# One mask matmul for both diagonal blocks of a second-query-tile attention unit

**Profiler page.** How to read it: one execution, slowest core, us unless ns; L and a number is a source line. 1 busy time by engine, 2 the same in 40 slices (tenths; PEclk the granted TensorE clock), 3 DMA queues, 4 the chain that set the end, 5 groups by cost and what they waited for, 6 DMA issues and landing times. The chain is left out here.

```text
span 2878.6 us, 45268 instructions
## 1 busy us (share of the span) xinstructions
PE 2667.2 (93%) x15112; PEld 2351.8 (82%) x15112; DVE 1489.2 (52%) x2818; ACT 1230.7 (43%) x3142; POOL 758.6 (26%) x770
## 2 busy tenths in 40 slices
PE   6999999999985888888869999999999999999998
PEld 5888888888974888878858888888888888888887
DVE  5777778777756999999942112221122221122211
ACT  4666666666644666666543222222222222222222
POOL 2423333233315766777500000000073000000000
PEclk9999999999977989998979999999999999999999
DMA  6564655646533444444344011111032111011100
GB/s 135 80 102 84 96 95 87 109 79 101 88 64 88 118 117 118 130 124 124 96 160 154 8 51 58 58 58 58 0 131 88 59 58 43 16 58 58 58 15 15
DMA packets 129902, 233.00 MB, mean 81 GB/s; under 512 B 12312, under 2 KB 20792, under 8 KB 129824
## 3 DMA queue, kind: packets, MB, share of 16 engines
q1 hardware_dynamic: 125104, 223.12, 32.3%
q0 software_dynamic: 2560, 8.39, 0.9%
q10 hardware_dynamic: 2160, 0.53, 0.1%
HBM read 131.18 MB, written 50.50 MB: 63 GB/s over the span
## 5 line engine op out<-in xcount | busy, mean ns | idle before, releaser
L1401 DVE TENSOR_TENSOR h_lo<-hid,h_hi 128x512 fp32r<-128x512 f32 x256 | 183.0, 715 | 1075.3 <-ACT h_hi L1339 1075.3
L1335 ACT ACTIVATE hid<-moe_bank,b_cols 128x512 f32<-128x512 f32 x256 | 176.6, 690 | 1021.1 <-PE moe_bank L747 1021.1
L745 PE MATMUL moe_bank<-z_hi,w_hi 128*128 128x512 f32 x1024 | 399.5, 390 | 2.7 <-DVE w_lo L1387 2.7
L746 PE MATMUL moe_bank<-z_lo,w_hi 128*128 128x512 f32 x1024 | 399.3, 390 | 0.0
L747 PE MATMUL moe_bank<-z_hi,w_lo 128*128 128x512 f32 x1024 | 399.1, 390 | 0.0
L745 PE MATMUL moe_bank<-w_hi,h_hi 128*128 128x512 f32 x1024 | 398.5, 389 | 0.1
L747 PE MATMUL moe_bank<-w_hi,h_lo 128*128 128x512 f32 x1024 | 398.4, 389 | 0.0
L746 PE MATMUL moe_bank<-w_lo,h_hi 128*128 128x512 f32 x1024 | 398.4, 389 | 0.0
L745 PE MATMUL conv_bank<-kv_hi,taps_hi 128*128 128x320 f32 (+1 forms) x640 | 220.1, 344 | 89.3 <-DVE terms L1017 88.4
L333 ACT ACTIVATE probs<-attn_bank,neg_max 128x128 f32<-128x128 f32 (+1 forms) x512 | 209.7, 420 | 65.0 <-DVE neg_max L446 64.6
L745 PEld LDWEIGHTS moe_bank<-z_hi,w_hi 128*128 128x128 f32 x1024 | 192.8, 188 | 43.1 <-issue 2.8
(11 more groups left out here) (184 smaller groups left out, 5874.9 us busy)
## 6 DMA issues: line engine op xcount, KB each, us to landing
q_stack<-r_hi SPq DMA_DIRECT2D x64, 256.0 KB, 5.6
k_stack<-r_hi SPq DMA_DIRECT2D x64, 256.0 KB, 5.9
z_hi<-zT_d SPq DMA_DIRECT2D x16, 1024.0 KB, 7.5
z_lo<-zT_d SPq DMA_DIRECT2D x16, 1024.0 KB, 9.4
x_rows<-x_d SPq DMA_DIRECT2D x16, 1024.0 KB, 8.3
x_in<-in_x SPq DMA_DIRECT2D x16, 512.0 KB, 4.5
q_stack<-r_lo SPq DMA_DIRECT2D x32, 256.0 KB, 7.0
k_stack<-r_lo SPq DMA_DIRECT2D x32, 256.0 KB, 7.3
```

What stands on the lines that cost most here:

```text
L745: pe.matmul(out, lhs[0], rhs[0], start=first, stop=False)
L746: pe.matmul(out, lhs[0], rhs[1], start=False, stop=False)
L1335: act.activation(hid[:, j % 2, :], h_bank[j % 4][:], ACT.Gelu_apprx_tanh, bias=b1_cols[:, e, j:j + 1]).then_inc(h_bank_free, 1)
L1401: dve.tensor_tensor(h_lo[:, j % 2, :], hid[:, j % 2, :], h_hi[:, j % 2, :].bitcast(F32), ALU.subtract).then_inc(h_low, 1)
```

**Old kernel.**

| | before |
|---|---|
| median time of 3 runs | 2879.09 us |
| span of the profiled execution | 2878.6 us (its own time is not listed apart from the three runs) |
| PE (TensorE matmul) busy, whole span | 2667.2 us, 93% |
| PE / DVE / ACT / POOL busy in the stretch 360 to 460 us | 94.85 / 77.29 / 61.17 / 36.03 us |
| granted TensorE clock in that stretch | 0.97 of full speed |
| PE instructions | 15112 |
| L554 score matmuls, whole kernel | 512, 54.3 to 849.7 us |

**Reference program.**

```python
q, k, v = (to_heads(q), to_heads(k), to_heads(v))
q = _rope(q)
k = _rope(k)
scale = 1.0 / jnp.sqrt(jnp.float32(HD))
att = jnp.einsum('bhqd,bhkd->bhqk', q, k) * scale
causal = jnp.tril(jnp.ones((t, t), dtype=bool))
att = jnp.where(causal, att, -jnp.inf)
att = jax.nn.softmax(att, axis=-1)
y = jnp.einsum('bhqk,bhkd->bhqd', att, v)
```

**Change tried.** In a unit of the second query tile the order of matmuls was: scores of head 0 (256 columns), mask on its last 128 columns, scores of head 1 (256 columns), mask on its last 128 columns. Now it is: scores of head 0, scores of head 1, and one mask matmul of 256 columns that writes columns 128 to 255 and 384 to 511 of the bank through a strided view; the mask is read twice through a view of stride 0. The first score matmul alone carries `start`. Units of the first query tile are as they were. There are 8 changed units in a batch, 128 in the kernel.

```diff
                 for j, r in enumerate(heads):
                     ins = pe.matmul(out[:, j * nk:(j + 1) * nk], q_stack[b.parity][0:96, place(g, r), qt * P:(qt + 1) * P],
-                                    k_stack[b.parity][0:96, place(g, r), 0:nk], start=not masked, stop=masked and j == nh - 1)
-                    if not masked:
-                        ins = pe.matmul(out[:, (j + 1) * nk - P:(j + 1) * nk], ident_b[:], mask_b[:], start=False, stop=True)
+                                    k_stack[b.parity][0:96, place(g, r), 0:nk], start=not masked and j == 0,
+                                    stop=masked and j == nh - 1)
+                if not masked:
+                    diagonal = view(out[:], nk - P, [[nk, nh], [1, P]])
+                    ins = pe.matmul(diagonal, ident_b[:], view(mask_b[:], 0, [[0, nh], [1, P]]), start=False, stop=True)
                 ins.then_inc(scores_done, 1)
```

**Outcome.** New time over old: 1.0039, so close to no change.

The changed kernel takes 2889.23 us (median of 5 runs, 2888.89 to 2896.88) against 2879.09 us before (5 runs, 2878.96 to 2883.64): a ratio of 1.0039, with a 95% interval of 1.0027 to 1.0051. It is about 10 us slower, where 9 us faster was forecast. The profiled execution took 2889.64 us, its span is 2887.9 us.

What follows compares the result with a forecast made beforehand. TensorE was taken to set attention's pace, busy 94.85 of 100 us. About 0.08 us for each of 128 units gave about 10 us, less a tenth about 9: 2870 us predicted, range 2864 to 2877.5 us.

Steps and rivals of the forecast that it cites:

- What TensorE's queue saves: Attention, second-query-tile units: 0.04 to 0.09 us less per unit, at 0.08 us and 128 units about 10 us.
- The low end of the sum: Attention, first score's end to last mask's end after the change: put at 0.23 us, in place of 0.32.
- What attention keeps of it: Attention: slots ending on the wait for exponentials give part back; a tenth taken off, about 9 us, 0.3%, left.
- Nothing behind attention changes: Stages after attention, experts included: claimed to stay as they were, so no time was added or taken off there.
- The way to a slower kernel that was named: Attention: strided mask write, or mask right behind a same-block score matmul, stalls TensorE 0.15 us a unit; near 2889 us.

**Why the prediction was wrong.**

The change made the kernel 10 us slower, where 9 us faster was forecast. The main cause is that it moved the code of the experts' loop, far behind attention, to a place from which the loop is loaded anew in each round: 10.0 us. And in attention nearly nothing arrived of the 9 us. The steps one by one; a slot is the stretch of TensorE's queue that begins with the scores of one unit, followed by the transposes of the exponentials of the unit before.

**What TensorE's queue saves: right.** The forecast was 0.04 to 0.09 us for each second-query-tile unit, 0.08 by the likeliest case, since the second score matmul no longer has to wait for weights behind a mask too short to hide them. In the changed kernel the two score matmuls and the one mask, in the timeline of TensorE:

```profile
420.99 0.48 PE L554 MATMUL attn_bank<-k_stack,q_stack 96*128 96x256 f32 x2
421.31 0.28 PE L559 MATMUL attn_bank<-mask_b,ident_b 128*128 128x256 bf16 x1
421.43 0.60 PE L566 MATMUL attn_bank<-ident,probs 128*128 128x128 f32 x4
```

From the start of the first score matmul to the end of the mask that is 421.59 - 420.99 = 0.60 us. In the kernel before such a unit takes 0.68 (411.82 - 411.14). Over nine batches and all eight changed units of each the means are 0.609 and 0.682 us, 0.073 less, which makes 9.4 us for 128 units. (The low end of the sum was added up wrong: 0.11 + 0.11 is 0.22 us, not 0.23, so the saving could have been up to 0.10; nothing hung on it.) The strided write of the mask stalls nothing.

**What attention keeps of it: wrong, by nearly all.** The step was "I take off a tenth": of 10 us, 9 would remain. Attention ended 0.6 us earlier in the two traces, which is less than traces of the old order differ among themselves (their last score matmul starts at 849.7, 846.4 and 849.9 us, that of the new order at 849.1 and 848.5). With the loop of the experts put back in place by 64 small matmuls the change is worth nothing that 10 runs can see: 2882.21 us beside 2881.37 (1.0007, 0.9996 to 1.0018). The clock hides no gain of 9 us: the kernel before with 128 small matmuls added behind attention, which was granted the same clock there as the changed one (0.97 from 102 to 760 us and 0.79 from 760 to 872 in both), has its last score matmul at 849.9 us, about 1 us behind the two with the new order. The waits of TensorE in the changed kernel, 102 to 760 us, against 30.1 us before:

```profile
PE attn_bank L566 <- ACT probs L333: 34.8, 37, 2.7
```

The means over nine batches, worked out from the starts and ends in the two traces, show where a batch of 50.82 us, now 50.77, takes back 8 x 0.073 us:

| slots | before, us | changed, us |
|---|---|---|
| 1, 2, 7: from the last mask's end to the transposes' start | 0.453, -0.163, 0.350 | 0.531, -0.093, 0.427 |
| 4, 8, 10, 11: length of the slot | 2.210, 4.645, 4.575, 4.570 | 2.127, 4.558, 4.506, 4.511 |
| 5: from the last mask's end to the transposes' start | 1.757 | 2.027 |
| 5: length of the slot | 7.91 | 8.15 |

In slots 1, 2 and 7 of the changed kernel the transposes wait for exponentials, and wait longer than before by just what the unit ahead of them became shorter (a negative number says that they enter before the modelled end of the mask). In slots 4, 8, 10 and 11 the slot does become 0.30 us shorter in sum. And slot 5, where the transposes of unit 4 wait behind the late load of x, gives 0.24 us of that back. Three traces with the old order have 1.76, 1.57 and 1.65 us in that place, two with the new order 2.03 and 1.96. The length of slot 5 is less sure: it varies by about 1 us (standard deviation 0.7 to 1.1) from batch to batch, so that a mean of nine batches is good to about 0.3 us. One part can be argued: what slots 1 to 4 save does not bring the load nearer. Why the savings of slots 8, 10 and 11 are lost there too is not settled: the load was issued 10.67 and 10.70 us into the batch in the two traces with the new order and 10.60, 10.51 and 10.54 in the three with the old one, by the mean of nine batches, and it spreads by 0.2 to 0.3 us from batch to batch. The prediction saw 34.2 us of this waiting in the stage and treated it as a few slots; but in four of the eight slots with a shorter unit that wait ends last, and the one in slot 5 seems to take from the other four as well. So this step of the prediction failed; by which way the 0.3 us that slots 4, 8, 10 and 11 save in a batch are lost stays open.

**"Nothing behind attention changes": wrong, and the main cause of the measured outcome.** The source behind attention is the same, but its place in TensorE's program is not. The change takes 128 instructions out ahead of the experts' loop. There each of the 7 jumps back then waits for code (7 waits on issue, a round of 175.2 to 176.1 us in place of 174.08), and the instruction queue moves 101 packets of 16 KB in place of 38. The experts take 10.0 us longer. With 64 one-column matmuls put into an idle wait ahead of the loop, the changed kernel went back to 38 packets and experts of 1389.4 us; with the same 64 in the kernel before, attention untouched, it had 102 packets and took 2890.6 us beside 2881.4; with 128 of them, one whole block, it was level again at 2880.7 us.

The Trainium skill, in "Advanced Engine Details and Errata", section "ISA Cache", states 128 KB of instructions for TensorE, in lines of 16 KB or 256 instructions. The traces agree on the 16 KB of a packet, and on half a line making the difference and a whole line none. In "Runtime: NRT & Kernel Launch", section "Instruction fetch mechanics", the Trainium skill says that a taken branch to a target outside the current window of 2 pages stops the engine until the target page has been fetched. The changed kernel's trace agrees on the stop, with 1.30 us of idle time on issue at one such jump. It is otherwise with the window: the kernel before jumps back seven times over six blocks and more with no packet on the instruction queue and 0.23 us from matmul to matmul, and here the measurement decides.

A round has 1536 matmuls and weight loads, six blocks of 256, and more with its waits. That all of it fits in one position, and that one block too many is touched in the other, is only argued, from the nine packets for each jump. What the runs show is that the position decides; how many blocks are held they do not show.

**The way to a slower kernel that was named** was another: a stall of 0.15 us at each mask, ending near 2889 us. The time came out there, but no mask stalls (0.609 us for a unit in place of 0.682); the agreement is chance.

**What to carry to other kernels.**

An edit of a few instructions moves all code behind it. Where a long hardware loop follows, compare its rounds, the "issue" waits and the packets of the instruction queue before you judge the edit; padding in an idle wait by the number of instructions that were removed tells the edit's own worth from the shift. And a saving on a busy engine can count only in slots in which no wait ends last, and a wait in another slot may still take it back: go through the slots one by one, and ask of each wait whether its releaser moves along with the saving.

**What was not expected of the hardware.**

A loop of over 1536 TensorE instructions ran for seven jumps without one packet on q8 in the kernel before, and with nine packets for each jump when it was moved by 128 instructions, with 1.1 to 2.2 us between the starts of the last and the first matmul of two rounds in place of 0.23. Moved by 256 it was resident again. And when VectorE's statistics were moved one slot later, out of a wait for a load, that wait went (24.6 us of it before, none after), yet TensorE waited as long as before, now for another result of VectorE (29.7 us in place of 30.1). The kernel became 39 us slower at the same size of that wait, while the granted clock of the stretch fell from 0.97 to 0.93.
